# Cross-attention with a routed FFN: the value products of a slot put ahead of the projections

## The diff under test

In every slot the value products, and in slot 0 the sum of the previous unit's probabilities, come directly after the scores; the projections, and in the last unit `wo_whole`, come after them. The loads of the output weights, which are issued in the last unit but one, stay as they were. No other engine's program is changed.

```diff
                     if c + 2 < ST * UNITS:
                         score(c + 2)
                         score(c + 3)
+                    weigh_values(c)
+                    weigh_values(c + 1)
+                    if jj == 0 and u > 0:
+                        sum_probs(u - 1)
                     if w < UNITS:
                         if jj == 0:
                             project_k(w, 0)
...
                         wo_whole(jj)
                     if jj >= 2 and group < GROUPS:
                         project_v(group, 2 * (u % 2) + jj - 2)
-                    weigh_values(c)
-                    weigh_values(c + 1)
-                    if jj == 0 and u > 0:
-                        sum_probs(u - 1)
             sum_probs(LAST)
```

## What the kernel has to compute

```python
x = x + xattn(_layernorm(x), ctx_1024, cos, sin, ..., Wq, Wkv, Wo, bo)
x = x + ffn(_layernorm(x), wg, W, b)          # 8 experts, one per token, with a capacity

def xattn(latents, context, ...):
    lat, ctx = layer_norm(latents, ...), layer_norm(context, ...)
    q = (lat @ Wq).reshape(b, n, HEADS, DHEAD).transpose(0, 2, 1, 3)
    k, v = jnp.split(ctx @ Wkv, 2, axis=-1)   # split into heads likewise
    k = apply_rope(k, cos[None, None], sin[None, None])
    attn = jnp.clip(jnp.einsum('bhnd,bhsd->bhns', q, k) * scale, -11.0, 11.0)
    attn = jax.nn.softmax(attn, axis=-1)
    out = jnp.einsum('bhns,bhsd->bhnd', attn, v)
    return out.transpose(0, 2, 1, 3).reshape(b, n, INNER) @ Wo + bo
```

## Baseline

| | before |
|---|---|
| median of three runs | 501.87 us (500.93 to 502.83) |
| the profiled execution's own time / its span | 500.61 us / 498.6 us |
| PE (TensorE matmul) busy | 461.5 us, 93% of the span |
| DVE (VectorE) busy | 413.4 us, 83% |
| ACT (ScalarE) busy | 234.1 us, 47% |
| POOL (GpSimd) busy | 151.8 us, 30% |
| chain that ended last, by engine | PE 86%, DVE 10%, DMA 1%, issue 1% |
| chain, largest lines | L983 (value products) 24%, L970 (scores) 19%, L931 10%, L954 9%, L1110 9% |

### One profiled run, no edit

The page is one execution under the profiler, slowest core; times in us unless marked ns, Lnnn a source line. Parts: engine busy times, 40 slices in busy tenths (PEclk is TensorE's granted clock), DMA queues, the critical chain, the costliest instruction groups (busy, mean ns, idle before and its releaser), DMA issues.

```text
span 498.6 us, 7077 instructions
## 1 busy us (share of the span) xinstructions
PE 461.5 (93%) x2540; PEld 287.5 (58%) x2540; DVE 413.4 (83%) x678; ACT 234.1 (47%) x320; POOL 151.8 (30%) x174
## 2 busy tenths in 40 slices
PE   0267879999999999999999999999999999999997
PEld 0256545555555655455555656455555556988875
DVE  5999988878898897988898798979897765678876
ACT  1555726456454745555564646456454441612000
POOL 4658940506233232505142232406132200000000
PEclk9999789999999999999999999999999999999999
DMA  8904023314331332334134224214132900000011
GB/s 191 259 26 43 1 28 79 33 33 44 95 47 26 55 79 42 33 95 44 27 40 107 42 23 104 31 35 45 30 42 37 274 23 22 23 0 1 2 42 42
DMA packets 36273, 28.00 MB, mean 56 GB/s; under 512 B 16744, under 2 KB 30064, under 8 KB 36240
## 3 DMA queue, kind: packets, MB, share of 16 engines
q0 software_dynamic: 6320, 8.53, 16.4%
q1 hardware_dynamic: 29920, 19.03, 13.0%
HBM read 17.98 MB, written 1.11 MB: 38 GB/s over the span
## 4 chain that ended last, share of the span: by engine, by line
PE 86%; DVE 10%; DMA 1%; issue 1%; ACT 0%; SPq 0%; DVEq 0%
PE psum L983 24%; PE psum L970 19%; PE psum L931 10%; PE psum L954 9%; PE psum L1110 9%; PE psum L914 4%; PE psum L1019 3%; PE psum L992 3%; PE psum L1026 2%; DVE probs L588 2%; DVE bn L578 2%; DMA attn_T<-in_ctx_dram 1%; DVE var L585 1%; DVE probs L684 1%; PE psum L1134 1%
## 5 line engine op out<-in xcount | busy, mean ns | idle before, releaser
L350 POOL DMA_DIRECT2D k_rot<-k_sin x128 | 115.9, 1421 | 227.5 <-DVE k_rot L653 227.5
L467 ACT ACTIVATE probs<-psum 128x1024 f32<-128x1024 f32 x128 | 127.9, 1027 | 78.2 <-PE psum L970 77.8
L983 PE MATMUL psum<-probs,v_sb 128*64 128x512 f32 x512 | 124.4, 606 | 0.1
L684 DVE TENSOR_SCALAR probs<-probs 128x1024 f32<-128x1024 f32 x128 | 89.0, 701 | 42.0 <-ACT probs L467 41.9
L692 DVE TENSOR_TENSOR psum_acc<-psum_acc,probs 128x1024 f32<-128x1024 f32 x96 | 118.1, 1230 | 3.3
L983 PEld LDWEIGHTS psum<-probs,v_sb 128*64 128x64 f32 x512 | 31.2, 136 | 53.6 <-issue 39.1
L970 PE MATMUL psum<-q_hi,k_hi 64*128 64x512 f32 x256 | 58.2, 451 | 0.3 <-ACT probs L467 0.3
L970 PEld LDWEIGHTS psum<-q_hi,k_hi 64*128 64x128 f32 x256 | 24.3, 186 | 54.7 <-issue 49.0
L970 PE MATMUL psum<-q_lo,k_hi 64*128 64x512 f32 x256 | 51.2, 395 | 0.0
L970 PE MATMUL psum<-q_hi,k_lo 64*128 64x512 f32 x256 | 50.9, 392 | 0.0
L448 ACT CAST k_hi<-k_rot 128x512 fp32r<-128x512 f32 x32 | 19.8, 620 | 46.7 <-DMA k_rot<-k_sin 46.7
(11 more groups left out here) (139 smaller groups left out, 701.8 us busy)
## 6 DMA issues: line engine op xcount, KB each, us to landing
k_rot<-k_sin POOLq DMA_DIRECT2D x128, 64.0 KB, 3.3
rden_b<-rden_scratch SPq DMA_DIRECT2D x32, 128.0 KB, 2.8
attn_T<-in_ctx_dram SPq DMA_DIRECT2D x4, 512.0 KB, 6.9
wqk_raw<-in_L_xattn_Wq_dram SPq DMA_DIRECT2D x8, 256.0 KB, 3.3
wqk_raw<-in_L_xattn_Wkv_dram SPq DMA_DIRECT2D x8, 256.0 KB, 3.6
wv_raw<-in_L_xattn_Wkv_dram SPq DMA_DIRECT2D x8, 256.0 KB, 3.7
W_nat<-in_L_ffn_W_dram SPq DMA_DIRECT2D x1, 2048.0 KB, 12.5
x_sb<-in_x_dram SPq DMA_DIRECT2D x2, 512.0 KB, 4.7
```

Source lines behind the costliest of these rows:

```text
L350: pool.dma_start(k_rot[to, half, :], k_sin[of, half, :], accum_op=ALU.add).then_inc(k_swapped[half], 16)
L467: nc.scalar.activation(probs[:, c % P_SLOTS, :, :], scores[c % 2], ACT.Exp, scale=SCALE).then_inc(exp_done, 1)
L684: nc.vector.tensor_scalar(chunk(c), chunk(c), E_MIN, E_MAX, ALU.max, ALU.min).then_inc(clipped, 1)
L983: last = nc.tensor.matmul(o_ps[head_rows(h), :], v_sb[:, u // 2 % 2, j, at + h * DHEAD:at + (h + 1) * DHEAD], probs[:, c % P_SLOTS, h, :], ...
```

## Measured

Change in run time: +0.83%.

The changed kernel takes 505.3 us (median of seven runs, 504.96 to 507.15) against 501.87 us before (by then seven runs, 499.24 to 503.42); the ratio is 1.0083, with a 95% interval of 1.0052 to 1.0114. It is slower: the two medians are 3.4 us apart, the ratio taken on 501.87 gives 4.2 us. The profiled execution took 507.03 us, 1.7 us above the median; its span is 505.0 us.

What follows compares the result with a forecast made beforehand. The prediction took TensorE to bound the kernel where the change acts. With nothing from the steady units and 0.7 us kept in the first unit, 501.87 - 0.7 = 501.2 us, between 499.0 and 503.4 us.

Steps and rivals of the forecast that it cites:

- the steady units neither gain nor lose: Both 90 us steady stretches: TensorE is busy throughout at full clock, matmuls unchanged, so nothing to gain; no wait expected.
- they could only lose at a late clip or a late projection: Steady units: loss only where an earlier value product meets an unfinished clip or a later projection hands on late.
- one slot in the steady stretch: Tightest slot seen, scores from 256.89 to 258.47 us: second chunk's clip ends at 258.47, leaving some 0.9 us free.
- The strongest way to the other side: Most of 64 slots: value products stalled 0.2 us, likely 3 us in all, giving 504.9; chance 0.12 of over 0.5% slower.
- the first unit would keep 0.7 us: First unit: value products (1.9 us) fill most of a 2.61 us bank wait, but later waits leave only 0.7 us gained.
- two waits for exponentials: First unit: the key cast at 73.50 us hangs on a transfer, exponentials queue behind it, and the next scores wait.

## Looking back

### Why the prediction failed: one slot of 64

**The main cause.** The change made the kernel slower by a ratio of 1.0083 through a single slot, the first of the last attention unit. There the first value product overwrites the PSUM bank of the previous unit's output and must wait for ScalarE's copy out of it. The copy stands in ScalarE's program behind a cast of keys, and the cast waits for the swap, four transfers of 64 KB that add the rotated halves of the keys. They are under way together with 3 MB of weights that are loaded just then. Before the change TensorE spent that wait applying the output weights (3.72 us), and the value products started 0.1 us after the copy was done. After it, this work comes behind the value products, TensorE stands for 5.11 us, and the eight products behind the wait take 3.36 us instead of 1.94 at a lower granted clock (a mean of 0.63 over these and the four matmuls behind them). With that slot's order alone put back, the kernel took 500.14 us, 0.9978 of the kernel before; with that slot's order alone changed, 505.24 us, a ratio of 1.0089. With 2 MB of the weights loaded later the new order cost nothing (500.52 us), and with the copy ahead of the cast nothing either (498.87 us; the kernel before took 501.12 us beside these runs): the order, the load and ScalarE's queue are all needed for the stall.

**The forecast.** It was 501.2 us, between 499.0 and 503.4, most likely no change; 505.3 us was measured, on the other side and outside the range.

**That the steady units neither gain nor lose: right.** TensorE was busy for the whole of 84 to 380 us at full granted clock in the kernel before, after and in the four runs with one thing changed, although ScalarE's wait for query projections nearly tripled (20.8 to 57.9 us in all): those waits lay off TensorE's path. From the second unit to the stalled slot the two profiled executions took 311.30 us before and 311.39 us after.

**That they could only lose at a late clip or a late projection: the step that failed.** The forecast counted the clip as what the value products wait for, as the description of the kernel ahead of it does, and worked it out for one slot in the steady stretch, with 0.9 us to spare. The first value product of a unit has a further wait, for the copy of the previous unit's output out of its PSUM bank. The forecast's sum put it at nothing and gave no reason; it measured 5.11 us, and 1.4 us of slow products behind it. In the steady stretch the copy does come in time (at 262.33 to 262.92 us in the kernel after, with the scores ahead of the product until 263.3). At the border of the last two units it doesn't, and the trace of the kernel before showed it: a cast that had waited 4.68 us, the copy behind it, and a value product 0.1 us after the copy.

**The strongest way to the other side: near in size by luck, wrong in kind.** The forecast named late projections and copies there, 0.2 us in most slots and some 3 us in all, which would have given 504.9 us. That is close to the measured 505.3 us, but the steady units lost nothing: the loss was one wait of 5.11 us and its slow products, in one slot.

**That the first unit would keep 0.7 us: about right in size, but not shown there.** Without the stall the new order was worth 1.1 us (0.9978 of 501.12 us, the interval being 0.2 to 2.1 us). In the trace of the kernel after, TensorE's wait of 2.61 us for a bank did vanish, and two waits for exponentials came in its place, 1.1 us in all, as forecast. But from unit 0's first scores to those of unit 1's first slot the traces took 29.5 and 27.2 us in the old order and 27.1, 27.0, 29.0 and 27.8 us in the new: single executions differ there by more than the gain, and no run isolated it.

**What stays open.** With that slot alone changed the kernel lost 4.5 us by the ratio, where its trace shows the slot 5.5 us longer (13.61 against 8.11). The old order has a wait of its own in some executions (0.54 us with the slot put back), which would narrow the gap. And each trace is of one execution: with both loads in place, the cast behind the swap started between 4.2 us (before) and 5.6 us (after) after the slot's first scores. So the 5.11 us are the stall of one execution, one of the two slowest of its seven, and not a mean.

### What to carry to other kernels

Work that stands between a producer and its reader can hide a wait from every list of waits; before moving it, look at each border of a stage, not at one steady slot, for a reader that starts within some tenths of a microsecond of its releaser. Here the reader's start (398.90 us) against the copy's end (398.80 us) was the sign, and 3.72 us of work in front of it was what hid it. Price every wait of the instruction that is moved up, the rare ones (first chunk of a unit) above all, and look for large loads that begin near there: the cure that cost nothing was to take the short copy out from behind the cast on ScalarE (0.9964 of the time before).

### What the runs showed of the hardware

- Four transfers of 64 KB that landed in 3.3 us (median) behind a 1 MB load alone took 6.6 to 6.9 us when 1 MB and 2 MB of loads had been issued on another queue 2 to 4 us before them.
- TensorE's granted clock dropped behind its long waits: a mean of 0.63 over the 3.9 us after an idle of 5.11 us, and 0.52 over the 2.9 us after the idle of 2.61 us in the first unit of the kernel before. After an idle of 2.02 us at the same place, in the run with one slot changed, it stayed at 1.00.
